# Layer 0 feed-forward of a two-layer cross-attention model: another order of TensorE's products

**Profile.** The page is one execution under the profiler, slowest core; times in us unless marked ns, Lnnn a source line. Parts: engine busy times, 40 slices in busy tenths (PEclk is TensorE's granted clock), DMA queues, the critical chain, the costliest instruction groups (busy, mean ns, idle before and its releaser), DMA issues.

```text
span 3633.5 us, 76990 instructions
## 1 busy us (share of the span) xinstructions
PE 3511.1 (97%) x24448; PEld 3197.5 (88%) x24448; DVE 2446.9 (67%) x5024; ACT 2164.6 (60%) x5225; POOL 1495.3 (41%) x1943
## 2 busy tenths in 40 slices
PE   6999998999999999999999999999999999989995
PEld 4667775899999999999999999999999999978995
DVE  5667673676777777767777776676777767766555
ACT  5889995455555565555556555555655555545773
POOL 5779896322222242222234222223422222365555
PEclk8999999999999999999999999999999999999998
DMA  9970000211001210100012001001210010126887
GB/s 358 362 253 1 37 1 18 83 29 35 29 29 38 74 54 29 34 30 29 29 49 87 29 29 35 29 29 37 92 36 29 29 35 29 53 91 242 286 278 251
DMA packets 99003, 302.01 MB, mean 83 GB/s; under 512 B 12064, under 2 KB 12064, under 8 KB 98080
## 3 DMA queue, kind: packets, MB, share of 16 engines
q1 hardware_dynamic: 93728, 283.29, 23.2%
q0 software_dynamic: 5120, 16.78, 1.4%
HBM read 233.97 MB, written 100.14 MB: 92 GB/s over the span
## 4 chain that ended last, share of the span: by engine, by line
PE 91%; POOL 3%; DVE 2%; ACT 2%; issue 2%; DMA 1%; another core or an unknown queue 0%; SPq 0%; POOLq 0%; DVEq 0%; ACTq 0%
PE ps L1122 65%; PE ps L1470 10%; PE ps L1204 2%; PE ps L1244 2%; PE ps L1225 2%; PE ps L1245 2%; PE ps L1581 1%; PE ps L1239 1%; ACT arena_r L1783 1%; POOL arena_r L890 1%; PE ps L1596 1%; PE ps L1379 1%; PE ps L1725 1%; PE ps L1258 1%; DVE arena_f L2276 1%
## 5 line engine op out<-in xcount | busy, mean ns | idle before, releaser
L1122 PE MATMUL ps<-arena_r 128*128 128x256 f32 (+3 forms) x17364 | 2685.7, 307 | 7.2 <-DVE arena_r L2196 3.3
L1122 PEld LDWEIGHTS ps<-arena_r 128*128 128x128 f32 (+1 forms) x17364 | 2357.0, 188 | 147.6 <-issue 8.5
L2196 DVE TENSOR_TENSOR arena_r<-ps,arena_r 128x512 fp32r<-128x512 f32 (+4 forms) x1512 | 789.2, 531 | 496.4 <-ACT arena_r L1783 494.8
L1783 ACT ACTIVATE arena_r<-ps 128x512 fp32r<-128x512 f32 (+5 forms) x1588 | 724.8, 475 | 627.0 <-PE ps L1470 348.5
L2244 DVE CUSTOM_DVE_ANT_0 arena_f<-ps,arena_f 128x801 f32<-128x801 f32 (+1 forms) x512 | 523.1, 1022 | 132.1 <-PE ps L1122 106.1
L860 POOL CAST arena_r<-arena_f 128x512 fp32r<-128x512 f32 x194 | 119.8, 618 | 1044.8 <-PE ps L1122 885.5
L1470 PE MATMUL ps<-arena_f 128*128 128x128 f32 (+1 forms) x3328 | 501.5, 273 | 7.1 <-DVE arena_r L2196 5.4
L1929 ACT ACTIVATE arena_f<-arena_f 128x1601 f32<-128x1601 f32 x256 | 417.3, 1631 | 114.2 <-DVE arena_f L2248 113.6
L1783 ACT ACTIVATE arena_r<-arena_f 128x512 fp32r<-128x512 f32 (+1 forms) x741 | 383.5, 540 | 47.2 <-DVE arena_f L2790 39.8
L1470 PEld LDWEIGHTS ps<-arena_f 128*128 128x128 f32 (+1 forms) x3328 | 384.7, 140 | 10.4 <-DVE arena_r L2196 6.8
L2276 DVE TENSOR_REDUCE arena_f<-ps 128x1 f32<-128x800 f32 (+1 forms) x256 | 252.2, 991 | 142.5 <-PE ps L1204 138.8
(11 more groups left out here) (194 smaller groups left out, 3088.2 us busy)
## 6 DMA issues: line engine op xcount, KB each, us to landing
xs_d<-arena_f SPq DMA_DIRECT2D x33, 1024.0 KB, 13.8
arena_f<-in_wq SPq DMA_DIRECT2D x66, 512.0 KB, 3.6
arena_f<-in_wo SPq DMA_DIRECT2D x64, 512.0 KB, 3.6
spare<-in_ctx_t SPq DMA_DIRECT2D x32, 800.5 KB, 8.8
arena_f<-in_wg SPq DMA_DIRECT2D x32, 512.0 KB, 5.1
arena_f<-in_wd SPq DMA_DIRECT2D x32, 512.0 KB, 3.8
arena_f<-in_wu SPq DMA_DIRECT2D x31, 512.0 KB, 6.0
arena_f<-xs_d SPq DMA_DIRECT2D x31, 512.0 KB, 4.4
```

Source lines behind the costliest of these rows:

```text
L1122: ins = pe.matmul(dst, left[a], right[c], start=start and n == 0, stop=stop and n == len(parts) - 1)
L1783: return act.activation(dst, src, ACT.Copy, **kw)
L2196: return dve.tensor_tensor(dst, src, raw(hi), ALU.subtract)
```

**Timings so far.**

- median of 3 runs: 3628.24 us (3627.89 to 3634.49)
- profiled execution, its own time: 3635.22 us
- span of the profiled execution: 3633.5 us
- TensorE busy: 3511.1 us, 97% of the span
- VectorE, ScalarE, GpSimd busy: 67%, 60%, 41%
- mean granted TensorE clock: 0.987
- layer 0 feed-forward on TensorE: about 586 to 670 us of the span

**Reference program.**

```python
x = x + _L0_xattn_ref(_layernorm(x), ctx_4096, ...)
x = x + _L0_ffn_ref(_layernorm(x), gate_w, base_w, base_b, lora_A, lora_B)
x = x + _L1_xattn_ref(_layernorm(x), ctx_4096, ...)
x = x + _L1_ffn_ref(_layernorm(x), ...)

def _L0_ffn_ref(x, gate_w, base_w, base_b, lora_A, lora_B):   # x 4 x 256 x 512, E = 8, K = 2, R = 16
    gate_logits = jnp.einsum('bsd,ed->bse', x, gate_w)
    weights, selected = jax.lax.top_k(gate_logits, K)
    weights = jax.nn.softmax(weights, axis=2)
    result = jnp.einsum('bsd,od->bso', x, base_w) + base_b
    w_full = jnp.sum(jax.nn.one_hot(selected, E) * weights[..., None], axis=2)
    low = jnp.einsum('bsd,erd->ebsr', x, lora_A)
    lora_out = jnp.einsum('ebsr,eor,bse->bso', low, lora_B, w_full)
    return result + 2.0 * lora_out
```

**Change tried.** Four moves on TensorE alone; no instruction of another engine changes.

- The output products of layer 0's last attention pair stand behind the transposes of the first batch, not ahead of them.
- The transposes of the next batch stand ahead of a batch's base products, not behind them. Two waits on ScalarE's copies ahead of transposes are left out.
- Behind the last base products, the last batch's adapters stand ahead of the first query products of layer 1, not behind them.
- The wait for ScalarE's last copies of weighted rows is left out ahead of the query products; the adapters have the same wait.

```diff
                     values0(s)
-                outputs0(ALL_PAIRS - 1)
...
                 pe.wait_ge(act_e, STEPS0)
-                transpose_x(4, nat2[0])
+                transpose_x(B, nat2[0])
+                outputs0(ALL_PAIRS - 1)
                 pe.wait_ge(dma_ffn, 64)
                 pe.wait_ge(dve_mq, 8 * ALL_PAIRS)
                 low_rank(0)
+                transpose_x(B + 1, nat2[1])
                 base(0)
                 for b in range(1, B):
-                    pe.wait_ge(act_xnT, 2 * (B + b))
-                    transpose_x(B + b, nat2[b % 2])
                     weighted(b - 1)
                     low_rank(b)
                     adapters(b - 1)
...
                     if b == B - 1:
-                        pe.wait_ge(act_xnT, 2 * (B + b + 1))
                         transpose_x(2 * B, nat3[0])
+                    else:
+                        transpose_x(B + b + 1, nat2[(b + 1) % 2])
                     base(b)
...
                 weighted(B - 1)
-                pe.wait_ge(act_lw, B * QT)
+                adapters(B - 1)
                 pe.wait_ge(dve_xnT, 2)
                 pe.wait_ge(pool_split, SPLIT0)
                 for q, pair in Q1_FIRST + list(Q1_STEPS.values()):
                     queries1(q, pair, q)
-                adapters(B - 1)
```

**Predicted.** The prediction took TensorE, busy for 97% of the span, to bound the kernel. Its terms, 1.4 + 5.4 + 4.8 + 1 = 12.6 us, came off 3628.24 us to give 3615.6 us, range 3609 to 3622.

**After the run.** The kernel needs nearly the same time, 0.18% less.

| | before | after |
|---|---|---|
| median | 3631.81 us (18 runs) | 3624.76 us (18 runs) |
| ratio, 95% interval | | 0.9982 [0.9976, 0.9989] |
| profiled execution: span | 3633.5 us | 3622.9 us |
| its granted TensorE clock, 582 to 680 us | 0.86 | 0.98 |

The kernel became 7.05 us faster (by the interval 4.0 to 8.7 us), 0.2% rounded and a little under that bound. The forecast was 12.6 us, from 3628.24 us, the median of three runs; over 18 runs that kernel's median is 3.6 us higher. The two profiled executions lie 10.6 us apart, but the one of before took 3635.22 us, 3.4 us over its median, and the one of after lies at its median. So part of the 10.6 us is the clock of that one execution, and the medians are the measure.

The account below looks back on a forecast made before the run.

Parts of the forecast that it names:

- four batches: Feed-forward, batches 1 to 3: low-rank products stand 6.9 us behind ScalarE; transposes ahead of base products return about 5.4 us.
- first seam: Start of the feed-forward: output products and first low-rank products each wait 0.8 us; transposes first saves 1.4 us.
- TensorE sets the time: Whole kernel: TensorE is busy for 97% of the span, so its waits for other engines are added up as savings.
- VectorE has room for the shorter batch: Feed-forward batches: VectorE can keep up when batches shorten, as it waits 10.8 us for adapters.
- The last seam: Last adapters to layer 1's transposes: residual and norm chain starts about 5.95 us earlier, queries end 1.7 us later; 4.8 us saved.
- 1 us of clock: Behind the last seam's idle time, 12 products take 2.93 us at TensorE's lower clock; less idle time returns 1 us.
- The forecast way to slower: Shorter batches make VectorE's gating late, TensorE waits more than it saved, later queries delay query norm: about 3638 us, slower 0.03.
- the 0.2% that was given a chance of 0.86: Whole kernel: chances were faster 0.86, within 0.2% 0.11, slower 0.03.

**Why the prediction was wrong.**

The main cause of the measured 7 us, in place of 12.6 us, is that GpSimd's work came in the way of the shorter batches. The moved transposes saved 2.7 us in the feed-forward's four batches and first seam (58.5 to 55.8 us, what was lost to the lower clock taken off), where 6.8 us were counted, because VectorE's work for a batch was held up beside GpSimd's, and TensorE then waited for GpSimd itself. With GpSimd's work held back and put in another order, and nothing else changed, the same stretch took 52.0 us, 6.6 us less than in the old order: of the 3.9 us that it is shorter than in the changed kernel, holding back alone gave 1.9 us, and the other order of the splits the rest. That kernel took 3617.4 us, 14.3 us less than before by five runs; up to the end of layer 1's first key transposes its trace accounts for 10.7 us of them (101.2 to 90.6 us, the first stretch at the upper clock), and the rest is open.

- That TensorE sets the time and that its waits can be hidden by placing transposes ahead: right. The waits of low-rank products for ScalarE fell from 6.9 to 1.1 us, and both waits of 0.8 us at the first seam went.
- "VectorE has room for the shorter batch": this is the step that failed. It was read from 10.8 us that VectorE waited for adapters, as a sum over the stage. These are two waits, of 6.1 us and 4.7 us, ahead of the residual sums of batches 2 and 3, and none of it lies at gating(1), VectorE's ranking and weighting for batch 1. VectorE before:

```profile
638.74 1.48 DVE L2652 TENSOR_TENSOR arena_f<-arena_f,ps 128x512 f32<-128x512 f32 x2 [6.14 <-PE ps L1390]
...
658.18 1.48 DVE L2652 TENSOR_TENSOR arena_f<-arena_f,ps 128x512 f32<-128x512 f32 x2 [4.70 <-PE ps L1390]
```

- In the changed kernel gating(1) runs beside both of GpSimd's bias sums and two context splits from end to end; it takes 10.3 us, where the same work for batch 0 takes 3.3 us, and TensorE waits 2.3 us for its weighted rows. The old order met GpSimd too, with the later part of that work: with the adapters' move alone gating(1) took 7.3 us, but ended 1.9 us before TensorE came for its rows. VectorE's own order has a share, as the norm of batch 3's rows ahead of it now lets gating(1) start 1.6 us behind its low-rank products; but it is not what made TensorE wait: with GpSimd held back until gating(1) was done, and that norm where it was, gating(1) took 3.3 us, the wait went, and the key and value products started 1.9 us earlier.
- Not seen at all: layer 1's first key and value products wait for GpSimd's last context split, which comes 18.7 to 18.9 us behind the variance root of batch 0's norm for layer 1 in both kernels. Before, that cost 0.25 us, after it 2.3 us; so what the last batch saved was handed to this wait. With the context splits ahead of the query splits the wait was gone.
- The last seam was counted as 4.8 us of waits and 1 us of clock, 5.8 us. The stretch from the last weighted rows to the first key transposes became 5.0 us shorter (27.32 to 22.28 us), and the adapters' move alone made the kernel 4.9 us faster. The sum came near by luck, as both of its terms were off. TensorE's idle time there fell by only 2.0 us (7.7 to 5.8 us), because new waits came in behind the moved adapters: 2.1 us of the last transposes for ScalarE's copies, and 2.4 us of the first key transposes for VectorE. The lower clock cost 3.4 us there before and nothing after. The stretch now ends with VectorE's work ahead of the key transposes, which the forecast did not count: with the adapters' move alone, where the lower clock still cost 1.6 us, it took the same 22.3 us, and that wait was 0.9 us in place of 2.4 us. Right behind the wait of 2.4 us products ran at the lower clock again and lost 1.6 us, where nothing was forecast to be lost. The 4.8 us also rest on a misreading, as the wait of 6.1 us is that of batch 2's residual sum, and batch 3's is 4.7 us; and they do not follow from the two figures given for them (5.95 less 1.7 us is 4.25 us).
- The sum by these stretches is 2.7 + 5.0 - 1.6 = 6.1 us, of the 12.6 us that were counted, and the two parts of the change alone gave 3.0 and 4.9 us, the former not clear of noise; the whole gave 7.05 us, within its interval of 4.0 to 8.7 us. The profiles' 10.6 us would have made the forecast look better than it was: in the profiled execution of before the TensorE groups of the first stretch lost about 6.6 us to a lower clock, where the run with the adapters' move alone, which has the same order there, lost 1.4 us.
- The forecast way to slower, VectorE's gating late, is what happened at a smaller price: 2.3 us once, not more than was saved. That it would come from GpSimd was not said. The time fell by 0.18%, short of the 0.2% that was given a chance of 0.86.

**What to carry to other kernels.**

When a wait is taken out, ask of every engine behind it what its work will now run beside, not only whether it has idle time in sum: here VectorE waited 10.8 us in all, but at other places, and still came late because its operations met another engine's. Look for waits of near zero in the profile before (0.25 us here): they mark a second chain that is just as long, and takes back whatever the first gives. Compare single profiles only after taking off what TensorE's groups lost to the lower clock (6.6 us in one execution here, 1.4 us in another of the same order). And check a forecast by its terms: here 4.8 and 1 us came out as 2.0 and 3.4 us.

**What the runs showed of the hardware.**

In these traces VectorE's elementwise operations with two inputs in SBUF are held while GpSimd runs an elementwise operation of its own: 0.17 us became 1.93 us, 0.28 us became 2.44 us. Where GpSimd's records give an end, the held operation ends 0.14 and 0.15 us behind it (606.77 us behind the bias sums' 606.63 us, 610.54 us behind the splits' 610.39 us). A reduction with one input ran through beside it, in 0.29 us. With GpSimd held back the operations with two inputs took 0.17 and 0.28 us. Not every operation with one input ran through: the two that apply a norm took 2.21 us beside GpSimd's work on the weights (599.75 us, after) and 1.00 us while GpSimd was idle (643.29 us). GpSimd paid less: its two bias sums took 5.00 us in the collision and 4.66 us when held back.

The Trainium skill's page "SBUF — State Buffer", section "Who interferes with whom", describes this as an exclusive lock: a VectorE instruction with two SBUF inputs contends with a GpSimd instruction that reads SBUF, and the second to issue fully blocks. This case's trace agrees, by the 1.85 to 2.44 us of gating(1), and with the one-input reduction that was not held.
